# Routing softmax maxima and row sums of a 16-wide-head attention stage: fewer transfers, earlier in the queue, and another ending for the last group

## The diff under test

The sixteen turned maxima of a group lie in 32 rows of their own by turns, and go to a_q2 in two transfers instead of four; these are issued ahead of the group's other transfers, and TensorE turns the maxima before the scores of the step instead of behind them. The sums of a group, so far 64 partitions of 32 elements, fill a_rs as 128 partitions of 64 elements, with each sum there four times, and each of 16 returned rows is broadcast to 4 instead of each of 4 to 16; the send of the sums waits for less. The last group has another way: ScalarE copies its output in two halves of the tokens, VectorE inverts each half in place over all 128 rows, and one DMA per half takes every second row to a_r; scaling and splitting go by halves too. The products of unit 1 with wo move behind the loop, around the last group's values. Lines that only carry the new column argument are left out.

```diff
-            self.a_mm = tensor(f, "a_mm", [P, 2, 2, P], F32R)
-            self.a_rs = tensor(f, "a_rs", [P, 2, 32])
+            self.a_mm = tensor(f, "a_mm", [P, 2, P], F32R)
+            self.a_rs = tensor(f, "a_rs", [P, 64])
...
-    AHEAD_RESULTS = {33: ((0, 0), (0, 1)), 34: ((0, 2), (0, 3)), 36: ((1, 0), (1, 1)), 37: ((1, 2), (1, 3))}
+    AHEAD_RESULTS = {33: ((0, 0), (0, 1)), 34: ((0, 2), (0, 3))}
...
+        self.back = sem(f"{tag}_back")
+        self.back_last = (self.back, self.m_in)
+        self.back_last_total = (32 * self.GROUPS_IN_ALL - 16, 32 * self.GROUPS_IN_ALL + 16)
...
-        pe.wait_ge(self.o_lo, 2 * u + 2)
+        pe.wait_ge(self.o_lo, 2 * u + 2 + (u == UNITS0 - 1 and t >= TB // 2))
...
-            pe.wait_ge(self.m_in, 64 * (g + 1))
+            pe.wait_ge(self.m_in, 32 * (g + 1))
...
         for n in range(self.LAST_STEP + 1):
             m = n - self.BEHIND
+            if n and n % self.GROUP == 0 and n <= H0:
+                self.turn_maxima(pe, n // self.GROUP - 1)
             if n < H0:
                 self.scores(pe, n)
-            if n and n % self.GROUP == 0 and n <= H0:
-                self.turn_maxima(pe, n // self.GROUP - 1)
             if m >= 0:
                 self.shifted_scores(pe, m)
             if n in self.FILL_STEPS:
...
                 self.result(pe, u, t)
             if m % self.GROUP == 1 and m > self.GROUP:
                 self.values(pe, m // self.GROUP - 1)
+        for t in pr.halves(TB)[0]:
+            self.result(pe, 1, t)
         self.values(pe, self.GROUPS_IN_ALL - 1)
+        for t in pr.halves(TB)[1]:
+            self.result(pe, 1, t)
         for u in range(2, UNITS0):
             for t in range(TB):
                 self.result(pe, u, t)
+
+    @staticmethod
+    def turned_rows(g):
+
+        return slice(32 * (g % 2), 32 * (g % 2) + 16)
     def maxima(self, dve, n):
...
-            at = 2 * TB * (i % 2) + TB * (i // 2) + q
+            at = self.turned_rows(g).start + 2 * TB * (i % 2) + TB * (i // 2) + q
...
     def maxima_lo(self, dve, g):
         pr = self.pr
         dve.wait_ge(self.m_hi, g + 1)
-        self.nc.vector.tensor_tensor(pr.a_mm[0:16, g % 2, 1, :], pr.ps[0:16, self.W, 0:P],
-                                     pr.a_mm[0:16, g % 2, 0, :].bitcast(F32), ALU.subtract).then_inc(self.m_lo, 1)
+        rows = self.turned_rows(g)
+        self.nc.vector.tensor_tensor(pr.a_mm[rows, 1, :], pr.ps[rows, self.W, 0:P],
+                                     pr.a_mm[rows, 0, :].bitcast(F32), ALU.subtract).then_inc(self.m_lo, 1)
     def mask_table(self, dve):
...
     def invert(self, dve, g):
         pr = self.pr
-        dve.wait_ge(self.relay, 64 * g + 32)
-        sums = pr.a_rs[0:64, g % 2, :]
-        self.nc.vector.reciprocal(sums, sums).then_inc(self.inv, 1)
+        dve.wait_ge(self.relay, 32 * (g + 1))
+        self.nc.vector.reciprocal(pr.a_rs[:], pr.a_rs[:]).then_inc(self.inv, 1)
+
+    def invert_last(self, dve, cols, n):
+
+        pr, g = self.pr, self.GROUPS_IN_ALL - 1
+        dve.wait_ge(self.copied, g + n + 1)
+        self.nc.vector.reciprocal(pr.n_xn[:, 1, cols], pr.a_o[:, g % 2, cols]).then_inc(self.inv, 1)
     def take(self, dve, item):
...
             if m % self.GROUP == 2 and m > self.GROUP:
                 self.invert(dve, m // self.GROUP - 1)
         last = self.GROUPS_IN_ALL - 1
-        self.invert(dve, last)
+        for n, tiles in enumerate(pr.halves(NT)):
+            self.invert_last(dve, token_columns(tiles), n)
         dve.wait_ge(self.o_lo, last)
-        dve.wait_ge(self.relay, 64 * (last + 1))
-        self.scale(nc.vector, last)
-        dve.wait_ge(self.o_hi, last + 1)
-        self.scaled_lo(nc.vector, last)
+        for n, tiles in enumerate(pr.halves(NT)):
+            cols = token_columns(tiles)
+            dve.wait_ge(self.relay, 32 * last + 16)
+            dve.wait_ge(self.back_last[n], self.back_last_total[n])
+            self.scale(nc.vector, last, cols)
+            dve.wait_ge(self.o_hi, last + n + 1)
+            self.scaled_lo(nc.vector, last, cols)
         def residual(t):
             dve.wait_ge(self.work, len(self.FILLS) + t + 1)
...
     def maxima_hi(self, act, g):
         pr = self.pr
         act.wait_ge(self.turn, g + 2)
-        after(act, self.m_in, 64 * (g - 1))
-        self.nc.scalar.copy(pr.a_mm[0:16, g % 2, 0, :], pr.ps[0:16, self.W, 0:P]).then_inc(self.m_hi, 1)
+        after(act, self.m_in, 32 * (g - 1))
+        rows = self.turned_rows(g)
+        self.nc.scalar.copy(pr.a_mm[rows, 0, :], pr.ps[rows, self.W, 0:P]).then_inc(self.m_hi, 1)
     def copy_out(self, act, g):
         pr = self.pr
         act.wait_ge(self.out, g + 1)
-        after(act, self.relay, 64 * (g - 1))
-        self.nc.scalar.copy(pr.a_o[:, g % 2, :], pr.ps[:, self.O, :]).then_inc(self.copied, 1)
+        after(act, self.relay, 32 * (g - 1))
+        parts = [slice(0, SEQ)] if g < self.GROUPS_IN_ALL - 1 else [token_columns(t) for t in pr.halves(NT)]
+        for cols in parts:
+            self.nc.scalar.copy(pr.a_o[:, g % 2, cols], pr.ps[:, self.O, cols]).then_inc(self.copied, 1)
     def fetch(self, act, item):
...
-        act.wait_ge(self.scaled, last + 1)
-        self.scaled_hi(self.nc.scalar.copy, last)
+        for n, tiles in enumerate(pr.halves(NT)):
+            act.wait_ge(self.scaled, last + n + 1)
+            self.scaled_hi(self.nc.scalar.copy, last, token_columns(tiles))
...
+    def scale(self, ops, g, cols):
-        pool.wait_ge(self.relay, 64 * (g + 1))
+        pool.wait_ge(self.back, 32 * (g + 1))
...
     def spread_maxima(self, sp, g):
         pr, u, at = self.pr, g // 2, 2 * (g % 2)
-        after(sp, self.m_in, 64 * g)
+        after(sp, self.m_in, 32 * g)
         for part, turned in ((0, self.m_hi), (1, self.m_lo)):
             sp.wait_ge(turned, g + 1)
-            for half in range(2):
-                row = P // 2 * half + 3 * HD0 + part
-                sp.dma_start(pr.a_q2[u][row:row + 1, at:at + 2, :].bitcast(F32),
-                             pr.a_mm[8 * half:8 * half + 8, g % 2, part, :].bitcast(F32)).then_inc(self.m_in, 16)
+            row = 3 * HD0 + part
+            sp.dma_start(pr.a_q2[u][row::P // 2, at:at + 2, :].bitcast(F32),
+                         pr.a_mm[self.turned_rows(g), part, :].bitcast(F32)).then_inc(self.m_in, 16)
     def send_out(self, sp, g):
         pr, rows = self.pr, slice(64 * (g % 2), 64 * (g % 2) + 64)
         sp.wait_ge(self.copied, g + 1)
-        after(sp, self.scaled, g)
-        sp.dma_start(pr.a_rs[0:64, g % 2, :], pr.a_o[1::32, g % 2, :]).then_inc(self.relay, 16)
+        sp.dma_start(pr.a_rs[:], pr.a_o[1::8, g % 2, :]).then_inc(self.relay, 16)
         after(sp, self.o_lo, g - 1)
         sp.dma_start(pr.a_oc[rows, :], pr.a_o[0::2, g % 2, :]).then_inc(self.relay, 16)
     def send_inverses(self, sp, g):
         pr, rows = self.pr, slice(64 * (g % 2), 64 * (g % 2) + 64)
-        lines = pr.n_xn[0:self.GROUP, 0, :]
+        lines = pr.n_xn[0:16, 0, :]
         sp.wait_ge(self.inv, g + 1)
-        after(sp, self.relay, 64 * g)
-        sp.dma_start(lines, pr.a_rs[0:64, g % 2, :]).then_inc(self.relay, 16)
-        sp.wait_ge(self.relay, 64 * g + 48)
-        after(sp, self.scaled, g - 1)
-        sp.dma_start(pr.a_r[rows, :], lines.unsqueeze(1).broadcast_to([self.GROUP, HD0, SEQ])).then_inc(self.relay, 16)
+        after(sp, self.scaled, g)
+        sp.dma_start(lines, pr.a_rs[:]).then_inc(self.back, 16)
+        sp.wait_ge(self.back, 32 * g + 16)
+        sp.dma_start(pr.a_r[rows, :], lines.unsqueeze(1).broadcast_to([16, 4, SEQ])).then_inc(self.back, 16)
+
+    def send_last(self, sp):
+
+        pr, g = self.pr, self.GROUPS_IN_ALL - 1
+        rows = slice(64 * (g % 2), 64 * (g % 2) + 64)
+        after(sp, self.o_lo, g - 1)
+        sp.wait_ge(self.copied, g + 2)
+        sp.dma_start(pr.a_oc[rows, :], pr.a_o[0::2, g % 2, :]).then_inc(self.relay, 16)
+        sp.wait_ge(self.scaled, g)
+        for n, tiles in enumerate(pr.halves(NT)):
+            cols = token_columns(tiles)
+            sp.wait_ge(self.inv, g + n + 1)
+            sp.dma_start(pr.a_r[rows, cols], pr.n_xn[1::2, 1, cols]).then_inc(self.back_last[n], 16)
     def load(self, sp, n):
         after(sp, self.w_lo, n - RAW_RING0 + 1)
...
             self.spread_queries(sp, 1, half, self.spread[1])
         for n in range(self.GROUP, self.LAST_STEP + 2):
             if n % self.GROUP == 0:
+                if n <= H0:
+                    self.spread_maxima(sp, n // self.GROUP - 1)
                 if n >= 3 * self.GROUP:
                     self.send_out(sp, n // self.GROUP - 3)
-                if n <= H0:
-                    self.spread_maxima(sp, n // self.GROUP - 1)
             if n % self.GROUP == 1 and n > 3 * self.GROUP:
                 self.send_inverses(sp, n // self.GROUP - 3)
             if n in self.KEY_STEPS:
...
-        last = self.GROUPS_IN_ALL - 1
-        self.send_out(sp, last)
-        self.send_inverses(sp, last)
```

(27 more changed lines are left out.)

## The program it belongs to

```python
x = x + 0.5 * gated_ffn(layernorm(x))       # hidden 1376
x = x + attention0(layernorm(x))            # 32 heads of 16, 8 key/value heads, causal
x = x + 0.5 * gated_ffn(layernorm(x))
x = x + 0.5 * dequantised_linear(layernorm(x))
x = x + attention1(layernorm(x))            # 32 heads of 128, rotary, causal
x = x + 0.5 * dequantised_linear(layernorm(x))

# attention0, the stage that is changed
scores = einsum('bihd,bjhd->bhij', q, k) * SCALE     # 512 x 512 per head, causal
attn = softmax(scores)
out = einsum('bhij,bjhd->bihd', attn, v)
return out.reshape(b, s, NH * HD) @ wo
```

## Where the time went without the edit

| what | before |
|---|---|
| time, median of 3 (lowest to highest) | 701.83 us (698.55 to 705.91) |
| the profiled execution: its time | 700.89 us |
| the profiled execution: span of its slowest core (core 3) | 699.1 us |
| spans of the 8 cores | 687.7 to 699.1 us |
| mean granted TensorE clock of core 3 | 0.941 |
| busy of the span: PE, DVE, ACT, POOL | 618.4, 384.6, 280.4, 337.9 us |
| share of PE in the chain that ended last | 55% |
| share of DMA, SyncE's queue (SPq), DVE and ACT in it | 12%, 8%, 14%, 5% |

### One profiled run, no edit

How to read it: one execution, slowest core, us unless ns; L and a number is a source line. 1 busy time by engine, 2 the same in 40 slices (tenths; PEclk the granted TensorE clock), 3 DMA queues, 4 the chain that set the end, 5 groups by cost and what they waited for, 6 DMA issues and landing times.

```text
span 699.1 us, 9736 instructions; the slowest of 8 cores (687.7 to 699.1 us)
## 1 busy us (share of the span) xinstructions
PE 618.4 (88%) x3645; PEld 494.7 (71%) x3645; DVE 384.6 (55%) x715; ACT 280.4 (40%) x599; POOL 337.9 (48%) x256
## 2 busy tenths in 40 slices
PE   6799998989978789079999978979998999899986
PEld 6688886866645555068888767867887888788765
DVE  4244006266534510062333287898988889898754
ACT  4333324115533443043333243644553545445441
POOL 3498654011131131117766373486756667675511
PEclk9899999979978979589999999999999999999999
DMA  8542200563242211243321064123224222223000
GB/s 249 138 128 96 49 1 0 78 136 53 55 76 43 49 18 22 64 165 106 122 68 23 0 203 130 46 74 103 68 75 119 62 76 91 90 76 91 1 1 30
DMA packets 28990, 53.80 MB, mean 77 GB/s; under 512 B 8592, under 2 KB 9488, under 8 KB 28816
## 3 DMA queue, kind: packets, MB, share of 16 engines
q1 hardware_dynamic: 28944, 53.19, 28.4%
HBM read 44.65 MB, written 0.52 MB: 65 GB/s over the span
## 4 chain that ended last, share of the span: by engine, by line
PE 55%; DVE 14%; DMA 12%; SPq 8%; ACT 5%; issue 4%; POOL 1%; DVEq 0%; POOLq 0%; ACTq 0%
PE ps L585 16%; PE ps L600 9%; DMA a_r<-n_xn 5%; PE ps L1712 5%; PE ps L1642 4%; PE ps L1629 3%; PE ps L1737 3%; PE ps L1673 3%; DMA hb<-in_deq_b 3%; SPq L1420 2%; DVE r_p L1786 2%; SPq L1409 2%; ACT r_p L1878 2%; PE ps L882 2%; DMA n_xn<-a_rs 2%
## 5 line engine op out<-in xcount | busy, mean ns | idle before, releaser
L710 DVE SCALAR_TENSOR_TENSOR f_h<-ps,f_bias,f_silu 128x512 f32<-128x512 f32 (+1 forms) x24 | 16.8, 705 | 123.3 <-ACT f_silu L685 123.3
L1170 DVE TENSOR_REDUCE a_nmax<-ps 128x1 f32<-128x512 f32 (+3 forms) x128 | 54.1, 481 | 41.5 <-PE ps L1073 41.0
L585 PE MATMUL ps<-xh,f_hi 128*128 128x512 f32 (+1 forms) x192 | 73.2, 381 | 4.1 <-DVE xl L401 4.1
L734 POOL TENSOR_TENSOR f_lo<-f_raw,f_hi 128x1024 fp32r<-128x1024 f32 x22 | 53.6, 2439 | 46.1 <-ACT f_hi L649 45.6
L585 PE MATMUL ps<-xh,f_lo 128*128 128x512 f32 (+1 forms) x192 | 72.8, 379 | 0.0
L585 PE MATMUL ps<-xl,f_hi 128*128 128x512 f32 (+1 forms) x192 | 72.7, 379 | 0.0
L1245 ACT ACTIVATE a_p<-ps 128x512 f32<-128x512 f32 (+1 forms) x96 | 43.9, 521 | 47.9 <-PE ps L1101 47.8
L1608 POOL TENSOR_TENSOR r_al<-r_raw,r_ah 128x512 fp32r<-128x512 f32 x40 | 53.6, 1358 | 15.3 <-ACT r_ah L1599 11.9
L1968 POOL TENSOR_TENSOR r_t<-r_t,r_sw 128x512 f32<-128x512 f32 x22 | 28.5, 1297 | 63.2 <-DVE r_sw L1821 63.2
L1099 PE MATMUL ps<-a_q,a_k 128*128 128x512 f32 (+3 forms) x128 | 43.4, 426 | 15.4 <-DMA a_q<-a_mm 15.1
L761 POOL TENSOR_TENSOR f_hl<-f_h,f_hh 128x512 fp32r<-128x512 f32 (+1 forms) x24 | 30.2, 1260 | 50.4 <-ACT f_hh L690 50.2
(11 more groups left out here) (185 smaller groups left out, 1847.3 us busy)
## 6 DMA issues: line engine op xcount, KB each, us to landing
r_raw<-in_at_w SPq DMA_DIRECT2D x80, 256.0 KB, 2.7
f_raw<-in_ffn_w SPq DMA_DIRECT2D x18, 769.0 KB, 4.7
a_raw<-in_at_w SPq DMA_DIRECT2D x10, 256.0 KB, 5.9
a_q<-a_qh SPq DMA_DIRECT2D x16, 128.0 KB, 4.9
x<-in_x SPq DMA_DIRECT2D x4, 256.0 KB, 5.1
a_k<-a_kh SPq DMA_DIRECT2D x16, 64.0 KB, 2.7
a_q<-a_ql SPq DMA_DIRECT2D x8, 128.0 KB, 5.3
a_oc<-a_o SPq DMA_DIRECT2D x8, 128.0 KB
```

The costliest lines, as they stand in the source:

```text
L585: last = self.nc.tensor.matmul(pr.ps[:, bank, tok], w[buf][:, cols], x[:, c, tok], start=(c == 0 and a == 0), stop=(c == C - 1 and a == 2))
L734: self.nc.gpsimd.tensor_tensor(pr.f_lo[buf][:, self.GATE_UP], pr.f_raw[buf][:, self.GATE_UP], pr.f_hi[buf][:, self.GATE_UP].bitcast(F32), ...
L1170: self.nc.vector.tensor_reduce(pr.a_nmax[:, g % 2, at:at + 1], pr.ps[:, bank, col:col + P * (q + 1)], AX.X, ALU.max, negate=True).then_inc ...
```

## On the chip

New time over old: 0.9588, so faster.

The changed kernel takes 673.62 us, median of 4 runs (672.61 to 678.37), against 702.17 us before (698.55 to 705.91, 4 runs beside them). The ratio is 0.9588 with a 95% interval of 0.9523 to 0.9653: faster by some 4%. The profiled execution took 672.61 us, its slowest core (core 6) 670.8 us.

A forecast was written before the change was run, and what follows sets the result against it. It took TensorE as bound by transfers that SyncE's queue issues in order. Savings of 6 us (maxima's waits), 5 (clock) and 10 (end) sum to 21 us, giving 681 us, range 670 to 692.

The forecast's parts named there:

- the round trip of the softmax sums: SyncE's queue, loop: sums wait for the scaling of the group before, so maxima come late; no saving of its own.
- The maxima's place in the queue: Loop, SyncE's queue: two transfers fewer and sums sent behind bring maxima some 3 us earlier per group; saves 6 of 12.6.
- The broadcast: Returned sums, spread across partitions: 6.86 us from four rows, estimated 3 us from sixteen.
- The clock: TensorE, loop: clock of 0.70 over 17 us is 5 us of lost work; fewer gaps give back 5 us.
- the rival that the prediction named: Loop: TensorE, turning before scores, stalls some 2 us in 8 groups, clock drops, broadcast no faster: 706 us; no own chance.
- The end: Last group's scaled output, TensorE's wait of 19.5 us: 10 us saved, 9 left for the group before to pass GpSimd.
- Each inversion of 256 elements: Last group's sums: at most 2.9 us, estimated 1.6, from 0.36 us for 32 elements.
- the last group's own path: Ending: trip out, inversion, trip back and broadcast shrink to inversion and one transfer; with scaling and splitting 6 to 7 us.

## Afterwards

### Why the prediction was right, and where its steps were not

The kernel gained 28.5 us (702.17 to 673.62), 27.6 of them in the changed stage (from the first split of turned maxima to the last low part of the output), and the main cause is the round trip of the softmax sums. Before, it was a ring: the sums of a group left only when the group before was scaled, and came back through a broadcast of 6.86 us, so that a trip every 15.5 us held up SyncE's queue and the end. The change made it 12.3 us, by a broadcast of some 3 us and a send that no longer waits for the scaling. With the broadcast and the wait put back and all else kept, the stage took 142.6 us instead of 120.8: 21.8 of the 27.6 us that it had gained. The broadcast alone put back took 13.4 us, the wait alone 2.9; the remaining 5.5 appear only when both are there, as then each trip waits in full for the one before. Each of these figures is from one execution, and the clock differs early in the loop. Behind ScalarE's first copy of an output, where the cores of each of these runs lie within 4 us, the stage took 123.0 us before, 91.6 changed and 110.7 with both put back: 19.1 of 31.4 us are the ring's (12.6 for the broadcast alone, 3.7 for the wait alone, whose cores overlap those of the changed kernel). The other 12 us come with the rest of the change.

- **The maxima's place in the queue.** The prediction held that the maxima were late because they queued behind the sums, and that fewer transfers and an earlier place would save 6 of 12.6 us. An earlier place alone saved nothing. The maxima sent first in the kernel before, and nothing else, made it no faster: 715.16 us against 709.08, with the stage at 154.1 us instead of 148.4. TensorE's waits for the copies did fall from 14.3 to 8.4 us (medians of the cores), but the time came back as 5.2 us of waits for VectorE's maxima and 3.7 us more at the end. The queue was late as a whole because of the round trip, which the prediction named second. With the long broadcast and the wait put back in the changed kernel, the loop behind the first copy still took 94.0 us instead of 101.3. Some 1.4 of these 7 us are products of unit 1 that moved out of the loop; how the rest divides between two transfers instead of four and the new order was not tried. Once the ring is gone, the order gains nothing: with it undone on TensorE and SyncE the stage took 119.3 us against 120.8. In the changed kernel the copies' waits are down to 0 to 2.1 us on the eight cores.
- **The broadcast.** Estimated at 3 us from sixteen rows, it took 3.38 us in the chain of waits. What the prediction did not count is that the long broadcast also held up the queue's next issues: with it alone put back, the six transfers right behind took SyncE 8.8 us to issue, and 3.9 in the changed kernel. In a window inside a broadcast from four rows the transfer engines were busy to 0.20 and moved 22 GB/s; in one inside a broadcast from sixteen, beside the last output's transfer, to 0.60 and 100 GB/s. By the Trainium skill, page "DMA: Bandwidth & Descriptors", section "Rules for kernel authors", an outermost dimension of fewer than 16 confines a transfer to at most that many of the 16 engines; these shares agree with it.
- **The clock.** The prediction gave back 5 us for a higher clock, by estimate; how much it gave by itself no run separates. In the loop behind the first copy of an output the clock rose to 0.96 to 1.00 on the eight cores, from 0.75 to 0.90. But ahead of it, from the first maxima on, it is 0.69 to 0.88, where it was 0.79 to 0.97: the rival that the prediction named, TensorE turning ahead of the scores and stalling, is real there. With the turn put back behind the scores this clock was 0.92 to 0.96 on all eight cores, TensorE's waits ahead of turns there fell from some 3 us to 0.9, and the stage took 115.6 us instead of 120.8. In the five kernels that turn first the stretch up to the first copy took 29.4 to 31.4 us, in the four that do not 24.2 to 26.2. So that part of the change costs some 5 us, which the rest covers.
- **The end.** 10 us saved were forecast, 12.7 measured (21.6 to 8.9 us from the last copy of an output); of TensorE's wait of 19.5 us, 9 were to be left, and 4.1 are. Each inversion of 256 elements took 1.72 us (1.6 estimated). But the forecast credited the last group's own path, and that is worth little: with this group sent over the common way the ending took 11.4 us, 2.5 more. Most of the rest comes from the trips of the groups before, which no longer lag when TensorE is done: before, the last sums waited from the copy at 275.6 us to 283.48 us for a scaling. With the long broadcast alone put back the ending took 13.5 us, with the wait also 16.5 (8.9 changed, 21.6 before).

The sum, 21 us, is three quarters of the 28.5 measured, and the time, 673.62 us, lies near the low end of the range of 670 to 692. That it lies inside is partly luck: the gain of the ring was booked in part under the maxima's order and the in-place inversion, and the 5 us that TensorE's earlier turn costs were made up by a larger gain than forecast elsewhere.

### What to carry to other kernels

Where one queue issues everything in order, look for the trip whose start waits for its own last end: its length, not any single wait that it causes elsewhere, is the price, and moving the victim ahead in the queue did not shorten it here (15.9 us between sends instead of 15.5). Broadcast across partitions from more rows where the source already has them: the same bytes took half as long from sixteen rows as from four (3.38 and 6.86 us). And turning something "as early as possible" on TensorE is no gain if it stalls there for another engine: here some 2 us more of waiting, with a lower clock behind it, cost some 5 us.

### What was not expected of the hardware

While a broadcast from four rows ran, the issue of another transfer behind it in the queue took 3.6 to 4.3 us instead of 0.6, on all eight cores of the four kernels that broadcast from four rows. It took 0.61 us at most on every core of the five that broadcast from sixteen, where it was issued right behind the broadcast too. That the few rows are the reason for this, and not the length of the transfer, was not tried. And the same program of the loop took between 108.3 and 116.7 us on the eight cores of one execution, and between 107.9 and 123.0 us in one with another ending. In the first most of this lies in the stretch up to the first copy, 26.5 to 33.4 us at a clock of 0.88 to 0.69; in the other, four cores had a clock of 0.81 behind it too, and took 88.7 to 89.2 us there instead of 81.5 to 84.7.
